# The last channel mix of an image kernel in two row halves of the matmul array, with output channels in two halves of 96

## The edit

The turned columns now lie at partitions 0 to 48 and 64 to 112 (`mix_all` is padded to 64 values a column), so that one matmul takes one column from one half of the array's rows, and its 96 output channels. A unit is four slots of two such matmuls, one for each side and each into a bank of its own; there are 16 units for the first 96 channels and then 16 for the rest. The transposes are no longer all done first: two batches, then a unit and the next batch in turn. ScalarE copies all batches. Three pairs of banks take the units in turn (four before), two banks the transposes. Channel quarters 0 and 1 are stored after unit 16, quarters 2 and 3 after unit 32. To make room, `boxed` now shares memory with `hop`, and its border is cleared for each image, in `box_out(0)`, where before it was cleared once.

```diff
--- before.py
+++ after.py
@@ -19,7 +19,7 @@
 WB = 8
 WO = WB - 2
 NBOX = BOX // WO
-T = 2 * (C1 + 1)
+T = 128
 EPS = 1e-5
 ROUND = 12582912.0
 TWO_PI = 6.283185
@@ -95,11 +95,11 @@
     edge[:C0, 0] = 0
     edge[(WB - 1) * C0:, 1] = 0
     tab["edge"] = edge
-    lane12 = np.zeros((128, 2 * CG))
-    lane12[[C1, 2 * C1 + 1]] = np.tile(np.eye(2), (1, CG))
+    lane12 = np.zeros((128, CG))
+    lane12[[C1, 64 + C1]] = 1
     tab["lane12"] = lane12
     keep = np.ones((128, 1))
-    keep[[C1, 2 * C1 + 1]] = 0
+    keep[[C1, 64 + C1]] = 0
     tab["keep"] = keep
     member = np.zeros((128, 2, G))
     for c in range(HALF):
@@ -117,11 +117,8 @@
     spread[:C0] = np.kron(np.ones((1, WB)), np.eye(C0))
     once["spread"] = spread
     spread = np.zeros((128, 128))
-    spread[:C1, :T] = np.kron(np.ones((1, 2)), np.eye(C1, C1 + 1))
+    spread[:C1] = np.kron(np.ones((1, 2)), np.eye(C1, 64))
     once["spread2"] = spread
-    lane2 = np.zeros((128, 2))
-    lane2[:T] = np.kron(np.eye(2), np.ones((C1 + 1, 1)))
-    once["lane2"] = lane2
     at, packed = {}, []
     for tables in (tab, once):
         start = 0
@@ -148,12 +145,13 @@
 
 
         image = sb("image", [128, C, W])
-        mix = sb("mix", [128, W, C1 + 1])
+        mix_all = sb("mix_all", [128, W, 64])
+        mix = mix_all[:, :, 0:C1 + 1]
         work_r = sb("work_r", [128, 4, C0 * W])
         FT = len(range(0, KW, WB)) * 128
         work_f = sb("work_f", [128, 2 * FT + 2 * C0 * KW])
-        boxed = sb("boxed", [128, NBOX, H + 2])
         hop = sb("hop", [128, 4, 512])
+        boxed = hop[:].rearrange("p a b -> p (a b)")[:, 0:NBOX * (H + 2)].rearrange("p (j h) -> p j h", j=NBOX)
         table = sb("table", [128, sum(k for _, k, o in at.values() if not o)])
         once_sb = work_r[:, 0, 0:sum(k for _, k, o in at.values() if o)]
         ps = ctx.enter_context(nc.psum_tensor("ps", [128, 8, 512], f32))
@@ -179,7 +177,7 @@
         blk_f = sb("blk_f", [128, C0 * WB])
         blk_p = sb("blk_p", [128, C0 * WB])
         blk_c = sb("blk_c", [128, C0 * WB])
-        blk_o = sb("blk_o", [128, C, 2])
+        blk_o = sb("blk_o", [128, C])
         bias_s = sb("bias_s", [128, C0])
         bias_f = sb("bias_f", [128, C0])
         bias_in = sb("bias_in", [128, C0])
@@ -204,7 +202,7 @@
         prod = sb("prod", [HALF, 2, 2, G])
         col1 = sb("col1", [HALF, 2, 2])
         mrep = hop[0:HALF, 0, 0:2 * 128].rearrange("p (s h) -> p s h", s=2)
-        const_o = hop[:, 1, 0:2 * C].rearrange("p (c w) -> p c w", w=2)
+        const_o = hop[:, 1, 0:C]
         yparts = sb("yparts", [128, GQ, 12])
         scratch = sb("scratch", [128, 1])
         newt = sb("newt", [128, G])
@@ -253,7 +251,7 @@
             "turned", "turned_out", "box_turned", "box_turned_out", "mag_mixed", "mixed_out",
             "box_mixed", "box_mixed_out", "whole", "fraction", "sine", "z_im", "z_re",
             "back_1", "back_1_out", "back_2", "back_squares", "back_copied",
-            "abs_sum", "abs_done", "t_turned", "t_turned_act", "t_turned_dve", "final", "final_out", "link")}
+            "abs_sum", "abs_done", "t_turned", "t_turned_act", "final", "final_out", "link")}
         loaded = [[sem(f"loaded{q}_{i}") for i in range(LOADS)] for q in range(Q)]
         stored = [[sem(f"stored{q}_{i}") for i in range(LOADS)] for q in range(Q)]
 
@@ -312,12 +310,14 @@
                 return work_r[:, m, s:s + blocks * 128]
             return work_f[:, m * FT + s:m * FT + s + blocks * 128]
 
-        FINAL = [(c, C // 3, 8) for c in range(0, C, C // 3)]
-        FINAL_UNITS = [(c, m, w, v) for c, m, w in FINAL for v in range(W // (2 * w))]
-        NF = len(FINAL_UNITS)
-        READY = (8, 16, 24, 24)
-
-        FINAL_BANK = (4, 6, 0, 2)
+        SLOTS, HALVES = 4, 2
+        FINAL_W = 2 * SLOTS
+        NX = W // FINAL_W
+        NF = NX * HALVES
+        FC = C // HALVES
+        READY = tuple(NX * (1 + q * HALVES // Q) for q in range(Q))
+
+        FINAL_BANK = (4, 6, 2)
         CONV_BANK = (0, 2, 6)
         PLANE_BANK = (0, 1, 6, 7)
 
@@ -336,7 +336,7 @@
                 for i, c in enumerate(parts_of(q)):
                     sp.dma_start(image[:, c, :], x_v[0, :, c, :]).then_inc(loaded[q][i], 16)
             with sp.Fori(0, N - 1) as n:
-                for q0, qs in ((0, (0,)), (1, (1,)), (2, (2, 3))):
+                for q0, qs in ((0, (0,)), (1, (1,)), (2, (2,)), (3, (3,))):
                     sp.wait_ge(S["final_out"], n * NF + READY[q0])
                     for q in qs:
                         for i, c in enumerate(parts_of(q)):
@@ -601,26 +601,35 @@
 
 
                 pe.wait_ge(S["abs_done"], n + 1)
-                for t in range(16):
-                    if t >= 4:
-                        pe.wait_ge(S["t_turned_act" if t % 2 == 0 else "t_turned_dve"], n * 8 + t // 2 - 1)
+                turned = work_r[:].rearrange("p a (b h) -> p (a b) h", h=128)
+
+                def turn_out(t):
+                    if t >= 2:
+                        pe.wait_ge(S["t_turned_act"], n * 16 + t - 1)
                     for i in range(4):
                         j = 4 * t + i
-                        last = turn(ps[0:T, t % 4, i * 128:(i + 1) * 128], mix[:, 2 * j:2 * j + 2, :], ident)
+                        last = turn(ps[:, t % 2, i * 128:(i + 1) * 128], mix_all[:, 2 * j:2 * j + 2, :], ident)
                     last.then_inc(S["t_turned"], 1)
-                turned = work_r[:].rearrange("p a (b h) -> p (a b) h", h=128)
-                for u, (c, m, w, v) in enumerate(FINAL_UNITS):
-                    if u < 4:
-                        for name in ("t_turned_act", "t_turned_dve"):
-                            pe.wait_ge(S[name], n * 8 + (u + 1 if u < 2 else u + 5))
-                    if u >= 4:
-                        pe.wait_ge(S["final_out"], n * NF + u - 3)
-                    for bank in range(2):
-                        o = ps[:, FINAL_BANK[u % 4] + bank, 0:w * m].rearrange("p (c w) -> p c w", w=w)
-                        for i in range(w // 2):
-                            last = mm(o[:, :, 2 * i:2 * i + 2], turned[0:T, (2 * v + bank) * (w // 2) + i, :],
-                                      blk_o[0:T, c:c + m, :], start=i == 0, stop=True, skip_group_check=True)
+
+                def final(u):
+                    half, x = divmod(u, NX)
+                    pe.wait_ge(S["t_turned_act"], n * 16 + SLOTS * x // 4 + 1)
+                    if u >= 3:
+                        pe.wait_ge(S["final_out"], n * NF + u - 2)
+                    for slot in range(SLOTS):
+                        for side in range(2):
+                            o = ps[:, FINAL_BANK[u % 3] + side, 0:SLOTS * FC].rearrange("p (c s) -> p c s", s=SLOTS)
+                            last = mm(o[:, :, slot], turned[64 * side:64 * side + C1 + 1, SLOTS * x + slot, :],
+                                      blk_o[64 * side:64 * side + C1 + 1, half * FC:(half + 1) * FC],
+                                      start=slot == 0, stop=True, skip_group_check=True)
                     last.then_inc(S["final"], 1)
+
+                turn_out(0)
+                turn_out(1)
+                for u in range(NF):
+                    final(u)
+                    if u < NX and SLOTS * (u + 1) % 4 == 0 and SLOTS * (u + 1) // 4 + 1 < 16:
+                        turn_out(SLOTS * (u + 1) // 4 + 1)
 
         @block.scalar
         def _(act):
@@ -753,13 +762,14 @@
                     if u == PAIRS + 2:
                         act.wait_ge(S["abs_sum"], n * PAIRS + PAIRS)
                         nc.scalar.activation(mix[:, :, C0:2 * C0], mix[:, :, C0:2 * C0], ACT.Sqrt).then_inc(S["abs_done"], 1)
-                for t in range(0, 16, 2):
+                for t in range(16):
                     act.wait_ge(S["t_turned"], n * 16 + t + 1)
-                    nc.scalar.copy(work_r[0:T, t // 4, 512 * (t % 4):512 * (t % 4) + 512], ps[0:T, t % 4, :])\
+                    nc.scalar.copy(work_r[:, t // 4, 512 * (t % 4):512 * (t % 4) + 512], ps[:, t % 2, :])\
                         .then_inc(S["t_turned_act"], 1)
 
         @block.gpsimd
         def _(pool):
+            pool.memset(mix_all[:, :, C1 + 1:64], 0.0)
             pool.memset(mix[:, :, C1:C1 + 1], 1.0).then_inc(S["ones_set"], 1)
             with pool.Fori(0, N) as n:
                 def square_sum(j):
@@ -842,7 +852,6 @@
             v.memset(half_pi[:], math.pi / 2)
             v.memset(bias_0[:], 0.0)
             dve.wait_ge(S["weights_in"], 19 * 16)
-            v.memset(boxed[:], 0.0)
             v.tensor_scalar(r_bsr, tab("average", C0), r_bs, 128.0, ALU.mult, ALU.mult)
             v.tensor_scalar(r_bfr, tab("average", C0), r_bf, 128.0, ALU.mult, ALU.mult).then_inc(S["setup_dve"], 1)
             for kx in range(3):
@@ -865,8 +874,7 @@
             v.tensor_copy(bias_0[:, 0:C0], r_b0)
             v.tensor_scalar(bias_p[:], r_bp, 1 / (2 * math.pi), None, ALU.mult)
             v.tensor_scalar(bias_q[:], r_bc, 1 / (2 * math.pi), None, ALU.mult)
```

(27 more changed lines are left out.)

## What the kernel has to compute

```python
x = x + conv3x3(_gn(x), L0_conv_w, L0_conv_b)            # layer 0
v = _gn(x)                                               # layer 1
x1 = _c1x1(v, conv1_w)                                   # 192 -> 48 channels
x_0o = _c1x1(x1[:, :16], conv_0_w, conv_0_b)
ifrft = jnp.abs(_frft2d(..., -angle))                    # 16 channels, fractional Fourier branch
x_1o = jnp.fft.irfft2(...)                               # 16 channels, Fourier branch
y = _c1x1(jnp.concatenate([x_0o, ifrft, x_1o], axis=1), conv2_w)   # 48 -> 192 channels
return x + y
```

## Where the time went without the edit

| | |
|---|---|
| time, median of 3 runs | 6828.49 us (6824.15 to 6828.5) |
| span of the profiled execution | 6821.4 us |
| TensorE busy | 6257.9 us (92%) |
| TensorE weight loads busy | 5255.6 us (77%) |
| VectorE busy | 4050.0 us (59%) |
| ScalarE busy | 1967.7 us (29%) |
| GpSimd busy | 778.8 us (11%) |
| DMA traffic | 411.69 MB, mean 60 GB/s |
| matmuls of the last mix, L621 | 713.1 us busy |
| adds of the last mix, L1157 | 466.0 us busy, 149.2 us idle before them |

### Profiler output for the unedited kernel

How to read it: one execution, slowest core, us unless ns; L and a number is a source line. 1 busy time by engine, 2 the same in 40 slices (tenths; PEclk the granted TensorE clock), 3 DMA queues, 4 the chain that set the end, 5 groups by cost and what they waited for, 6 DMA issues and landing times.

```text
span 6821.4 us, 102617 instructions
## 1 busy us (share of the span) xinstructions
PE 6257.9 (92%) x37270; PEld 5255.6 (77%) x37270; DVE 4050.0 (59%) x7491; ACT 1967.7 (29%) x3120; POOL 778.8 (11%) x613
## 2 busy tenths in 40 slices
PE   7899898998989989899898998989989899898997
PEld 4877868778687886878868788687886878768787
DVE  6555575556755457564665656656456565565754
ACT  1321413224132241321323223232232422324222
POOL 0100202002020020200202002020020200202001
PEclk9999999999999999999999999999999999999998
DMA  3050050500405014050140501305023050220502
GB/s 84 1 149 1 9 141 1 149 1 19 131 1 149 1 29 121 1 149 1 41 109 1 149 1 52 98 1 149 1 62 87 1 149 1 72 78 1 149 1 75
DMA packets 796889, 411.69 MB, mean 60 GB/s; under 512 B 9568, under 2 KB 796080, under 8 KB 796208
## 3 DMA queue, kind: packets, MB, share of 16 engines
q1 hardware_dynamic: 796336, 404.29, 22.1%
HBM read 202.93 MB, written 201.33 MB: 59 GB/s over the span
## 4 chain that ended last, share of the span: by engine, by line
issue 88%; POOL 9%; PE 2%; POOLq 0%; DVE 0%; ACT 0%; DVEq 0%; ACTq 0%
POOL work_r L771 1%; POOL work_r L767 1%; POOL work_r L775 1%; POOL work_r L785 1%; POOL mix L817 1%; POOL work_f L785 1%; POOL work_f L775 1%; POOL work_f L767 1%; PE ps L621 1%; POOL work_r L779 1%; POOL work_f L779 1%; POOL work_f L771 1%; PE ps L563 0%; PE ps L564 0%; PE ps L579 0%
## 5 line engine op out<-in xcount | busy, mean ns | idle before, releaser
L429 PE MATMUL ps<-w1s,work_r 96*128 96x48 f32 x8192 | 975.7, 273 | 0.0
L429 PEld LDWEIGHTS ps<-w1s,work_r 96*128 96x128 f32 x8192 | 966.1, 194 | 0.0
L396 PE MATMUL ps<-image,band 128*128 128x384 f32 x2048 | 858.2, 501 | 5.9 <-ACT image L630 5.9
L397 PE MATMUL ps<-image,band 128*128 128x381 f32 x2048 | 835.2, 490 | 0.0
L398 PE MATMUL ps<-image,band 128*128 128x381 f32 x2048 | 831.9, 488 | 0.0
L992 DVE COPY work_r<-ps 96x512 f32<-96x512 f32 x512 | 349.9, 686 | 779.7 <-PE ps L439 777.7
L951 DVE SCALAR_TENSOR_TENSOR image<-ps,rstd,image 128x768 f32<-128x768 f32 x512 | 517.0, 1010 | 470.9 <-PE ps L398 470.9
L621 PE MATMUL ps<-blk_o,work_r 98*128 98x128 f32 x6144 | 713.1, 278 | 17.8 <-DVE image L1157 17.8
L621 PEld LDWEIGHTS ps<-blk_o,work_r 98*128 98x128 f32 x6144 | 698.8, 193 | 30.7 <-DVE image L1157 30.7
L630 ACT ACTIVATE image<-image,nmean 128x768 f32<-128x768 f32 x512 | 431.3, 922 | 895.9 <-DVE dev L930 769.7
L767 POOL TENSOR_TENSOR work_r<-work_r 128x512 f32<-128x512 f32 x64 | 80.5, 1258 | 5112.3 <-ACT work_r L675 5112.3
(11 more groups left out here) (201 smaller groups left out, 8464.1 us busy)
## 6 DMA issues: line engine op xcount, KB each, us to landing
image<-x SPq DMA_DIRECT2D x256, 768.0 KB, 9.0
out<-image SPq DMA_DIRECT2D x256, 768.0 KB, 7.8
table<-tables SPq DMA_DIRECT2D x1, 1098.0 KB, 5.1
work_r<-once SPq DMA_DIRECT2D x1, 334.0 KB, 5.3
w1t_sb<-w_t SPq DMA_DIRECT2D x1, 36.0 KB, 4.3
work_r<-w_t SPq DMA_DIRECT2D x1, 36.0 KB, 2.0
wraw<-l_w SPq DMA_DIRECT2D x1, 4.5 KB, 5.1
wraw<-l_b SPq DMA_DIRECT2D x1, 0.5 KB, 4.8
```

What stands on the lines that cost most here:

```text
L396: mm(o, band[:, 1, :], image[:, c, :], start=True, stop=False)
L397: mm(o[:, :, 1:W], band[:, 0, :], image[:, c, 0:W - 1], start=False, stop=False)
L429: last = mm(o, work_r[0:HALF, b % 4, (4 * half + i) * 128:(4 * half + i + 1) * 128], w1s[:, half, :], start=half == 0, stop=half == 1)
```

## Expected

The prediction took each image's last mix as bounded by TensorE, then the DMA load. From 6828.5 us, 15 images add 20 us and the last saves about 12 us: 6838 us, range 6800 to 7085.

## Timing with the edit

The kernel now needs 0.63% more time.

| | before | after |
|---|---|---|
| time, median | 6827.32 us (4 runs, 6824.15 to 6828.5) | 6869.4 us (4 runs, 6868.42 to 6870.44) |
| ratio to before | | 1.0063, 95% interval 1.0048 to 1.0077 |
| span of the profiled execution | 6821.4 us | 6868.6 us |

The change makes the kernel 0.63% slower, 42 us. The groups of the page that answer to the last mix: L622 are its matmuls, L1167 the adds, L914 the statistics of the next image (line, engine, operation, shapes, count | busy us, mean ns | idle before, releaser).

A forecast was written before the change was run, and what follows sets the result against it.

The forecast's parts named there:

- The DMA as the limit of the mix: Last mix of each image: TensorE limits first, then the DMA, whose load of the next image's data still takes 17.5 us.
- The row halves run at once: TensorE in the last mix: if two row halves really overlap, 128 pairs of halves take 14.3 us.
- main rival: Last mix: half loads stay sequential, unit with transposes 2.24 us, quarter 16 us later, kernel 7085 us; no separate chance given.
- Release 1 to 3 us later: Last mix: the sixteenth add, freeing the first quarter, ends 1 to 3 us later than the eighth did, near 848 to 850 us.
- A shorter tail by 1.5 us: VectorE at the end of the last mix: smaller adds, estimated 0.95 us each, make the tail 1.5 us shorter.
- Clearing the border costs 0.7 us an image: VectorE, box border: two clears for each image, where it has no idle time, about 0.7 us together.
- The last image saves 12 us: Last image's mix: with no next image to load, it saves about 12 us.
- Times that add up: Whole kernel: stage changes summed directly, each of 15 images gaining or losing about 1 us, +20 us in all.

## Looking back

### Why the prediction was right in direction and short in size

**Main cause.** The kernel became slower because the first channel quarter of the finished image is let go later, so the next image's data arrives later, and VectorE, with ten adds queued behind the statistics of that data, waits for it. In the second image the quarter is freed 27.5 us after the last mix begins (22.8 before); in the mean of 14 images the data is there after 44.4 us (40.2 before), and the next image starts after 63.0 us (61.13 before). This is shown from both sides. With half as many passages between transposes and half-array matmuls, the quarter went 2.5 us earlier, and the kernel took 6829.4 us, as the kernel before (ratio 1.0007). With the matmuls of the two row halves issued apart, the data came 8.0 us later, the last add ended 7.9 us later, and the kernel took 6997.13 us. In the changed kernel and these two the last add ends 15.8 us behind the data. Of the change's 3.2 us an image, 1.87 us lie in this stage: the release comes 4.7 us later, the load takes 0.5 us less and what follows the data 2.4 us less. The other 1.3 us lie in stages that the change hardly touches; with half as many passages they went too (362.26 us outside the mix, against 363.41 in the changed kernel and 362.10 before), but what makes them stays open in part (last point below).

**The DMA as the limit of the mix: right.** The forecast said that the load, not TensorE, ends the mix, and that freeing the quarter after half of the units instead of a third gives back what faster matmuls win. TensorE's matmuls of the mix fell from 713.1 to 599.5 us busy, and VectorE's wait for data rose from 73.2 to 159.8 us.

**The row halves run at once: right.** A load and matmul pair takes 0.057 us against 0.112. The Trainium skill says in "TensorE: Matmul & The Clock Gate", Part 3, that matmuls in different row groups run at once; this trace agrees, by the 0.057 us. The order of issue has a part in it: with the two halves issued apart, a unit between transposes took 1.59 us and not 1.06. The forecast's main rival, loads one behind another (7085 us), did not come.

**Release 1 to 3 us later: the step that failed.** It was 4.7 us. The forecast added 7.2 us of transposes, 14.3 us of load and matmul pairs and some 2.5 us up to the first sums, and had no term for the passages between transposes and pairs. A round of one batch of four transposes and one unit of 16 pairs took 1.65 us where the two alone take 0.45 and 0.91: 0.29 us lost a round, about 4 us over 14 rounds. With two batches and two units a round it was 1.49 us for one of each.

**A shorter tail by 1.5 us: short.** From data to the end of the last add it was 15.8 us against 18.2, 2.4 us less.

**Clearing the border costs 0.7 us an image: right in size, but no cost by itself.** The two clears take 0.31 us each. The kernel before with the new layout alone, clears and padding, took 6823.99 us, ratio 0.9999: later stages absorbed the delay. In the changed kernel 0.6 us of delay arise at the clears and are still there at the next last mix. The forecast's direction hung on this term: without it its sum would be half a microsecond an image, less 12 us for the last image, 6824 us and no slowdown. That the kernel was slower for the reason given, a later release, is not luck; that the forecast's figure lay on the slow side is in part.

**The last image saves 12 us: wrong.** It saved 1.4 us (74.0 us from the start of its mix to the end, against 75.4). Its adds end after 41.8 us, not 51.3, but the stores wait for the release. Windows of the last image after, from just behind the sixteenth add on:

```profile
6822.90:6836.40 13.50, 12.49 (x224) 12.32 (x222) 13.49 (x16) 0.00 (x0) 0.00 (x0) 1.00 0.99 279
6836.40:6868.60 32.20, 0.00 (x0) 0.00 (x0) 0.00 (x0) 0.00 (x0) 0.00 (x0) 0.54 0.97 275
```

and before, from about the eighth add on:

```profile
6768.70:6797.30 28.60, 27.36 (x246) 27.17 (x244) 19.56 (x17) 0.00 (x0) 0.00 (x0) 1.00 0.78 221
6797.30:6821.40 24.10, 0.00 (x0) 0.00 (x0) 0.02 (x1) 0.00 (x0) 0.00 (x0) 0.57 0.93 261
```

The last columns are the granted clock, the DMA share and GB/s. After, the DMA is 97 to 99% busy from the release to the end, 32.2 us beyond the last add. The 12 us were the adds' share, and the adds do not end this stage. (The forecast's sum, 6828.5 + 20 - 12, is 6836 to 6837 us; it gave 6838.)

**Times that add up: wrong, and the forecast had no term for it.** Of the 47.2 us between the two profiled executions, 29.5 us lie in 15 longer mixes, 18.9 us in the rest of those images, less about 1.2 us at both ends. The rest is not a fixed cost of the changed code, as the layout alone is free, and with statistics moved behind the last add, or with two batches and two units a round, the same code outside the mix took 0.55 and 1.15 us less an image. Over five kernels whose mix takes 60.35 to 61.28 us, the period of an image is 423.21 to 423.54 us; at 63.0 us (the change) it is 426.41. The kernel before, with two clears put on VectorE's path so that the mix takes 63.94 us, had a period of 426.62 us and took 6870.77 us, as slow as the change. With the halves issued apart it was 433.2 to 434.2 us in ten images and 436.0 to 436.2 in four. So in these runs small gains and losses of a stage are taken up, and a larger one costs a whole step of some 3 us. Part of the extra time lies where TensorE's granted clock is at 1.2 GHz: the matmuls behind the image's first mix took 7.23 us at a mean granted clock of 0.57 of full speed in the changed kernel, 6.17 us at 0.68 before. Clock changes at instants that do not move with the work would explain steps. The traces show such instants: the rise of the clock in these matmuls comes 423.25 us after that of the image before, 13 times in a row, in the kernel before, though its last mixes begin 422.80 to 423.66 us apart, and 426.67 us after, 13 times in a row, with the two clears. No run moved the clock and nothing else, so that it makes the steps stays open. The Trainium skill says in "TensorE: Matmul & The Clock Gate", "What's actually happening", that the gate's window runs free and does not restart with a kernel. The instants that do not follow the work fit this; a restart with a kernel no run here tests.

### What to carry to other kernels

Before crediting a faster matmul stage, find what the next stage waits for, and ask when the change frees that buffer: here halving the time of a load and matmul pair, while freeing the first quarter after half of the units instead of a third, made the kernel slower. If an in-order engine has work that needs no data queued behind a wait for data, moving the wait to its end tells at once how much that order costs. Where a loop's period takes up small changes, judge a change by the period of several images and not by one stage.

### What the runs showed of the hardware

Passing from whole-array transposes to half-array matmuls and back cost TensorE about 0.29 us a round, a fifth of the round. Units of the two halves issued apart took 1.59 us with transposes between them and 1.1 us without, so part of the overlap seems to come across units. A clear of 1.64 us on VectorE between two images delayed the next image's first copy by nothing: the pause there was 2.66 us without it and 2.49 us with it. Before the last image, whose program stands behind the loop and which has no such pause, the same clear delayed that copy by 2.0 us. In the kernel before TensorE's granted clock rose behind the first mix at instants 423.25 us apart, and with two clears 426.67 us apart, in 14 images each, to a hundredth of a microsecond, while the starts of the last mixes wandered against them by up to 0.8 us.
